# A running count marked on TensorE in layer 0, and layer 1's steps in another order, in a two-layer graph network

## The diff under test

Layer 0: a new matrix `minus_same` holds −2^19 on its diagonal, and `before` becomes `before_or_same`, the same matrix with +2^19 on its diagonal. PE's `rank` for a group adds 2^19 to the count of the edge's own bucket, and takes it away again, by one more matmul, when the next group comes. All counts are below 2^19, so the own bucket's is the largest of a row. `pick_rank` and the product are gone: `place` takes the maximum over the buckets straight from `ps_rank`, and ACT's two copies subtract 2^19 by a bias (`Identity` in place of `Copy`). PE now waits for `position_ready` in place of `rank_read`. In DVE's list `place` stands where `pick_rank` stood.

Layer 1: PE's list begins with `read_window` and then has `weights_first`, which was the other way round. ACT's list begins with `low` (lag 7, was 5), `middle` (lag 5, was 4, and stood near the end) and `high`. DVE's `without_middle` has lag 4, was 3.

```diff
+                nc.vector.tensor_scalar(minus_same[:], diff_i[:], 0.0, -MARK, ALU.is_equal, ALU.mult)
+                nc.vector.memset(minus_mark[:], -MARK)
+                nc.vector.drain()
+                nc.vector.tensor_tensor(before_or_same[:], before_or_same[:], minus_same[:], ALU.subtract)
...
-                        need(pe, rank_read, n)
+                        need(pe, position_ready, n)
...
+                            nc.tensor.matmul(ps_rank[:, 0:G * HALF], minus_same[:], of_group((u - 1) % U),
+                                             start=False, stop=True, skip_group_check=True)
-                        nc.tensor.matmul(ps_rank[:, 0:G * HALF], before[:], of_group(u),
+                        nc.tensor.matmul(ps_rank[:, 0:G * HALF], before_or_same[:], of_group(u),
...
-                        pipelined(pe, [(1, weights_first), (0, read_window), (1, weights_second), (OFFSET * U + 5, sum_block)])
+                        pipelined(pe, [(0, read_window), (1, weights_first), (1, weights_second), (OFFSET * U + 5, sum_block)])
...
-                            nc.scalar.activation(dest[:, u, :], position[:, u, :], ACT.Copy).then_inc(dest_ready, 1)
-                            nc.scalar.activation(of_tiles, position[:, u, :], ACT.Copy).then_inc(dest_ready, 1)
+                            nc.scalar.activation(dest[:, u, :], position[:, u, :], ACT.Identity, bias=minus_mark[:]).then_inc(dest_ready, 1)
+                            nc.scalar.activation(of_tiles, position[:, u, :], ACT.Identity, bias=minus_mark[:]).then_inc(dest_ready, 1)
...
-                        pipelined(act, [(5, low), (4, high), (0, find_reads), (0, take_rows), (after + 3, relative), (4, address),
-                                        (after + 3, measure), (4, middle), (after + 4, find_which)])
+                        pipelined(act, [(7, low), (5, middle), (4, high), (0, find_reads), (0, take_rows), (after + 3, relative), (4, address),
+                                        (after + 3, measure), (after + 4, find_which)])
...
-                    def pick_rank(turn, u):
-                        n = turn * U + u
-                        need(dve, ranked, n + 1)
-                        nc.vector.tensor_tensor(rank_prod[:, RING[u]], ps_rank[:, 0:G * HALF].rearrange("p (g b) -> p g b", g=G),
-                                                member[:, u], ALU.mult).then_inc(rank_read, 1)
...
-                        nc.vector.reduce_sum(position[:, u, :], rank_prod[:, RING[u]], AX.X).then_inc(position_ready, 1)
+                        nc.vector.reduce_max(position[:, u, :], ps_rank[:, 0:G * HALF].rearrange("p (g b) -> p g b", g=G),
+                                             AX.X).then_inc(position_ready, 1)
...
-                                        (1, multiply_second), (0, find_member), (1, pick_rank), (3, without_high), (2, reduce), (1, place)])
+                                        (1, multiply_second), (0, find_member), (1, place), (3, without_high), (2, reduce)])
-                        pipelined(dve, [(after + 6, add_block), (0, along_products), (3, without_middle), (0, along_sums), (1, reduce),
+                        pipelined(dve, [(after + 6, add_block), (0, along_products), (4, without_middle), (0, along_sums), (1, reduce),
```

More of the change, by code:

```diff
@@ L68 @@
 TALLY = 100
+MARK = float(2 ** 19)
 RING = (0, 1, 2, 0, 1)
@@ L199, in build @@
         entry_code = sb("entry_code", [P, ENTRIES])
-        before = sb("before", [P, P], BF16)
+        before_or_same = sb("before_or_same", [P, P], BF16)
+        minus_same = sb("minus_same", [P, P], BF16)
+        minus_mark = sb("minus_mark", [P, 1])
         not_before = sb("not_before", [P, P], BF16)
@@ L345, in _ @@
                 nc.vector.tensor_scalar(eye[:], diff_i[0:F0, 0:F0], 0.0, None, ALU.is_equal)
-                nc.vector.tensor_scalar(before[:], diff_i[:], 0.0, None, ALU.is_gt)
+                nc.vector.tensor_scalar(before_or_same[:], diff_i[:], 0.0, None, ALU.is_gt)
+                nc.vector.tensor_scalar(minus_same[:], diff_i[:], 0.0, -MARK, ALU.is_equal, ALU.mult)
+                nc.vector.memset(minus_mark[:], -MARK)
+                nc.vector.drain()
+                nc.vector.tensor_tensor(before_or_same[:], before_or_same[:], minus_same[:], ALU.subtract)
                 nc.vector.tensor_scalar(not_before[:], diff_i[:], 0.0, None, ALU.is_le)
@@ L605, in pass_semaphores @@
             ranked = named("ranked", (0,))
-            rank_read = named("rank_read", (0,))
             position_ready = named("position_ready", (0,))
@@ L635, in pass_semaphores @@
             return (scattered, ways_in, high_ready, rest_ready, middle_ready, low_rest_ready, payload_ready, member_ready,
-                    ranked, rank_read, position_ready, dst_back, in_ready, rows_ready, hidden_out, added, preset, hid_mm, hid_ready, w_done, mult_done,
+                    ranked, position_ready, dst_back, in_ready, rows_ready, hidden_out, added, preset, hid_mm, hid_ready, w_done, mult_done,
                     same_ready, msg_ready, summed, sums_taken, dest_ready, shifted, offset_ready, turned, filled,
@@ L640, in edge_pass @@
         def edge_pass(layer, windowed, semaphores, table_rows=None):
-            (_, _, _, _, _, _, _, _, _, _, _, dst_back, in_ready, rows_ready, hidden_out, added, preset, hid_mm, hid_ready, w_done, mult_done,
+            (_, _, _, _, _, _, _, _, _, _, dst_back, in_ready, rows_ready, hidden_out, added, preset, hid_mm, hid_ready, w_done, mult_done,
              same_ready, msg_ready, summed, sums_taken, dest_ready, shifted, offset_ready, turned, filled,
@@ L1066, in conv_pass @@
             (scattered, ways_in, high_ready, rest_ready, middle_ready, low_rest_ready, payload_ready, member_ready,
-             ranked, rank_read, position_ready, _, in_ready, _, hidden_out, _, preset, hid_mm, hid_ready, w_done, mult_done,
+             ranked, position_ready, _, in_ready, _, hidden_out, _, preset, hid_mm, hid_ready, w_done, mult_done,
              _, msg_ready, _, _, dest_ready, _, _, turned, filled,
@@ L1114, in conv_pass @@
                     member = sb(name("member"), [P, U, G, HALF], BF16, on=st)
-                    rank_prod = sb(name("rank_prod"), [P, max(RING) + 1, G, HALF], on=st)
                     position = sb(name("position"), [P, U, G], on=st)
@@ L1470, in find_member, with place @@
                                                 ALU.is_equal).then_inc(member_ready, 1)
-                    def pick_rank(turn, u):
+                    def place(turn, u):
                         n = turn * U + u
                         need(dve, ranked, n + 1)
-                        nc.vector.tensor_tensor(rank_prod[:, RING[u]], ps_rank[:, 0:G * HALF].rearrange("p (g b) -> p g b", g=G),
-                                                member[:, u], ALU.mult).then_inc(rank_read, 1)
-                    def place(turn, u):
-                        n = turn * U + u
-                        need(dve, rank_read, n + 1)
                         need(dve, dest_ready, dests * (n - U + 1))
-                        nc.vector.reduce_sum(position[:, u, :], rank_prod[:, RING[u]], AX.X).then_inc(position_ready, 1)
+                        nc.vector.reduce_max(position[:, u, :], ps_rank[:, 0:G * HALF].rearrange("p (g b) -> p g b", g=G),
+                                             AX.X).then_inc(position_ready, 1)
                     def find_which(turn, u):
```

## The program it belongs to

```python
w = relu(edge_attr @ w1 + b1) @ w2 + b2          # one matrix for each edge
msg_s = einsum('ei,eij->ej', x[dst], wa) * inv
msg_v = einsum('ei,eij,ec->ejc', x[dst], wb, sh1) * inv
out = segment_sum(msg, src, N) / maximum(count, 1)
# batch norm, then the second convolution on s0 and v0:
path_a = einsum('ei,eij->ej', s0[dst], wa)
path_b = einsum('eic,ec,eij->ej', v0[dst], sh1, wb) / sqrt(3)
node1 = segment_sum((path_a + path_b) * c, src, N) / maximum(count, 1)
# then x = layernorm(x + bn(node1)), and a relational layer that sums over dst
```

## Baseline

| | us |
|---|---|
| median of 3 runs | 14038.48 (14037.4 to 14041.89) |
| the profiled execution | 14039.53 |
| its span in the trace | 14037.7 |
| layer 0: stage A, stage B | 374 to 1240, 1240 to 4663 |
| layer 1: stage A, stage B | 5180 to 6040, 6040 to 9664 |

### One profiled run, no edit

One profiled execution on the slowest core, in us unless ns is written; L12 is line 12 of the kernel. 1 busy time (PEld: TensorE's weight loads), 2 busy tenths in 40 slices (PEclk: granted clock), 3 DMA queues, 4 the chain that ended last, 5 costly groups with the idle time before them and its releaser, 6 DMA issues. The chain is left out here.

```text
span 14037.7 us, 332519 instructions
## 1 busy us (share of the span) xinstructions
PE 9682.2 (69%) x70369; PEld 5690.5 (41%) x70370; DVE 10947.9 (78%) x24695; ACT 7266.7 (52%) x20881; POOL 9021.0 (64%) x9389
## 2 busy tenths in 40 slices
PE   2888787877778437766666666664377777777776
PEld 2545555555555324444444444443223333333332
DVE  7888999999999666677777777777677777777776
ACT  0656777777777534455555555555433333333332
POOL 0777766666666217776666666663277777777775
PEclk9999999999999668788888888886688888888887
DMA  1333333334333223333333333332122222222221
GB/s 73 91 87 98 103 102 103 102 102 103 103 103 102 63 60 62 61 67 63 65 64 64 65 63 64 65 65 48 41 40 40 40 40 40 40 40 40 40 40 31
DMA packets 1487782, 942.28 MB, mean 67 GB/s; under 512 B 780995, under 2 KB 1395115, under 8 KB 1486267
## 3 DMA queue, kind: packets, MB, share of 16 engines
q1 hardware_dynamic: 1187672, 796.44, 25.0%
q0 software_dynamic: 300000, 144.60, 5.8%
HBM read 729.67 MB, written 210.18 MB: 67 GB/s over the span
## 5 line engine op out<-in xcount | busy, mean ns | idle before, releaser
L1192 POOL DMA_INDIRECT sorted<-payload_1w,dest_1w x3125 | 3007.3, 962 | 1504.1 <-issue 926.6
L1192 POOL DMA_INDIRECT sorted<-payload_0w,dest_0w x3125 | 3033.9, 971 | 1302.3 <-issue 823.4
L761 POOL DMA_INDIRECT rows_2w<-x_tab,idx_2w x3125 | 2956.6, 946 | 1337.0 <-issue 952.4
L1237 PE MATMUL ps_w_1w<-w_sb,hid_1w 128*128 128x320 f32 x6250 | 2534.3, 547 | 1036.0 <-DVE prod_1w L1423 1034.8
L810 PE MATMUL ps_w_2w<-rel_parts,onehot_2w 128*128 128x272 bf16 x9375 | 1907.1, 321 | 1024.7 <-DVE prod_2w L1005 964.9
L1237 PE MATMUL ps_w_0w<-w_sb,hid_0w 128*128 128x320 f32 x6250 | 2051.4, 460 | 339.9 <-DVE prod_0w L1423 268.2
L1237 PEld LDWEIGHTS ps_w_1w<-w_sb,hid_1w 128*128 128x128 f32 x6250 | 1342.9, 233 | 1635.5 <-DVE prod_1w L1423 1170.8
L871 ACT ACTIVATE in_window_2w<-distance_2w,ones 128x640 f32<-128x640 f32 x625 | 517.3, 828 | 2317.0 <-PE ps_sum_2w L826 2316.9
L1005 DVE TENSOR_TENSOR prod_2w<-ps_w_2w,rows_2w 128x544 f32<-128x544 f32 x1250 | 1030.9, 862 | 607.0 <-DMA rows_2w<-x_tab,idx_2w 593.9
L810 PEld LDWEIGHTS ps_w_2w<-rel_parts,onehot_2w 128*128 128x128 bf16 x9375 | 722.0, 105 | 1910.7 <-DVE prod_2w L1005 1099.9
L826 PE MATMUL ps_sum_2w<-in_window_2w,msg_2w 128*32 128x128 f32 x6250 | 1425.1, 315 | 4.5 <-DVE msg_2w L1041 4.5
(11 more groups left out here) (301 smaller groups left out, 15390.7 us busy)
## 6 DMA issues: line engine op xcount, KB each, us to landing
got_0w<-sorted SPq DMA_DIRECT2D x875, 120.0 KB, 2.0
targets_0w<-short SPq DMA_DIRECT2D x625, 160.0 KB
targets_1w<-short SPq DMA_DIRECT2D x625, 160.0 KB
types_2w<-short SPq DMA_DIRECT2D x625, 160.0 KB
feat_0w<-eaT SPq DMA_DIRECT2D x625, 120.0 KB
hidden<-hid_0w SPq DMA_DIRECT2D x625, 120.0 KB
hid_1w<-hidden SPq DMA_DIRECT2D x625, 120.0 KB
got_1w<-sorted SPq DMA_DIRECT2D x875, 65.0 KB, 1.8
```

What stands on the lines that cost most here:

```text
L761: nc.gpsimd.indirect_dma_start(out=rows[:, u, g, :], out_offset=None, in_=table, in_offset=bass.IndirectOffsetOnAxis(ap=idx[:, u, frm, g:g ...
L1192: nc.gpsimd.indirect_dma_start(out=table, out_offset=bass.IndirectOffsetOnAxis(ap=dest[:, u, g:g + 1], axis=0), in_=payload[:, u, g, :], i ...
L1237: mm = nc.tensor.matmul(ps_w[:, g, 0:W], hid[:, u, g * P:(g + 1) * P], w2_sb[:, layer, :], start=True, stop=True)
```

## Measured

The kernel now needs 4.8% less time.

The changed kernel takes 13360.57 us (median of 4 runs, 13358.47 to 13362.19) against 14040.18 us before (4 runs): a ratio of 0.9516, interval 0.9499 to 0.9532. The profiled execution has a span of 13357.1 us where it was 14037.7: 680.6 us less.

What follows compares the result with a forecast made beforehand. VectorE was taken to bound layer 0's stage B, a loop of waits layer 1's, GpSimd both stages A. 14,039.5 - 494 (layer 1) - 189 (layer 0) + 1 = 13,357, less 1.05: 13,356 us; range 13,240 to 13,620 us.

Steps and rivals of the forecast that it cites:

- the forecast's own range: 13,280 to 13,510 us: layer 1 at 6.31 to 6.6 us a group, layer 0 gaining 130 to 202 us.
- What bounds the stages: GpSimd bounds both stages A at 6.31 to 6.35 us a group, VectorE layer 0's stage B, waits layer 1's.
- The loop of one slot in layer 1: Layer 1's stage B: ScalarE's middle, behind take_rows, read_window, weights_first and multiply_first, holds VectorE's without_middle; 1.52 us a group goes.
- 6.40 us, 0.09 above the floor: Layer 1's stage B at 6.40 us a group after the change, bounds 6.30 and 6.85; gain 494 us.
- the three things that I put there: Layer 1, stage B: weights wait for the window (no cost), later summing (1.5 us a turn), two-slot payload buffers.
- the second rival: Layer 1's wait returns at TensorE's window: 7.1 us a group, 13,698 us; sign, over 0.5 us on reads; chance 0.06.
- GpSimd slower beside a denser VectorE: GpSimd's scatters lengthen with VectorE's load by 8 ns; in layer 1 that would add 20 us, inside the 0.09 us.
- Layer 0, VectorE's term: Layer 0, stage B: product 404 and sum 396 ns removed, maximum 413 added; 387 ns a group, 189 us gained.
- The maximum from PSUM: Layer 0, VectorE's added maximum over 245 elements: 413 ns from the rows, bounds 386 and 679; the skill gave 461.
- TensorE's cover of 0.18 us: Layer 0: TensorE's 0.84 us wait for VectorE's adds shrinks by 0.39 and by the added matmul's 0.27, to 0.18.
- ScalarE's 0.40 us: Layer 0: of ScalarE's 0.98 us wait for VectorE, 0.40 us a group stays after 0.39 and 0.19 are taken.
- the first rival: TensorE's clock becomes layer 1's bound, nine tenths low: 6.85 us a group, gain 274 us, 13,576 us; chance 0.13.

Runs made afterwards that it cites:

- dve_extra: The changed kernel with one more VectorE comparison of 245 elements in each group of layer 0; 13556.51 us, ratio 0.9651.
- pe_extra: The changed kernel with one more TensorE matmul of 245 columns, by zeros, in each rank of layer 0; 13364.80 us, ratio 0.9516.
- l1_lags: The changed kernel with TensorE's list of layer 1 as before, weights_first ahead of read_window; 13362.22 us, ratio 0.9513.

## Looking back

### Why the prediction came out, point by point

The time was forecast at 13,356 us and measured at 13,360.6. That it is so close is luck, since the errors of its terms nearly cancel: layer 0 was put 34 us too high (189 against 155.4), layer 1 18 us too low (494 against 511.8), and 13 us came from elsewhere. The lower end of the forecast's own range, 13,280, does not come out of the terms named for it; 14,039.5 - 538 - 202 gives 13,299.

- *What bounds the stages.* Shown for the changed kernel. GpSimd's floor of 6.31 us in stage A came back in stage B as 6.36 us, and an instruction added to GpSimd cost both stages of layer 1 the same 0.21 us a group. That VectorE bounds layer 0 is shown by `dve_extra` (all of an added instruction is paid) with `pe_extra` (none of it).
- *The loop of one slot in layer 1.* Shown, and by more than the change itself: each of three ways to loosen it (the window first, the lags and places, two lags alone) takes the pace to 6.44, 6.36 and 6.36 us. The prediction's chain had five links, and it did not say that cutting one of them brings nearly all or all of it, which is what the runs show for the two that were cut. One more slot between `middle` and `without_middle`, with `low` behind it, would have done.
- *6.40 us, 0.09 above the floor.* Measured 6.36. Of the three things that I put there, the wait at the window is real: 405.2 / 314.6 = 1.29 us a group on TensorE, where the prediction said that `reads` is ready a slot early and costs nothing. It costs no time, but not for that reason: `l1_lags`, without the window first, has the same pace. My reading, not tested by itself, is that ScalarE is held until scatters have landed (314.5 us) while GpSimd is busy, so that what waits there waits for GpSimd. Of the sign named for the second rival, over 0.5 us a group with a pace above 6.6, only the first half came. None of the three things is needed for the 0.04 us above the floor that were measured. The scatters themselves grew, from 652.20 / 681 = 958 ns in stage A to 2362.65 / 2445 = 966 ns in stage B, and five times that is 0.04 us.
- *GpSimd slower beside a denser VectorE.* The scatter in layer 1's stage B went from 963 to 966 ns, 3 ns where the rule's share had been put at 8. In layer 0's it went from 972 to 2399.29 / 2444 = 982 ns, with VectorE at 95% before and after. So the prediction's "the scatters are the same" does not hold there: with the gap of 0.305 us the floor of layer 0's stage B is some 6.43 us, not 6.35.
- *Layer 0, VectorE's term.* This is the step that failed: 404 + 396 - 413 = 387 ns, where 318 were measured (155.4 us / 489). Its mechanism was right; the size was taken from durations. An instruction's duration overlaps with the next one's start, and a full queue is paid start to start, as the experiment with the added instruction shows. Before, `rank_prod` started 0.32 us behind `member`, and what came next 0.32 us behind `rank_prod`; the duration of 0.40 was never what the queue paid. Here are VectorE's rows of the kernel before in layer 0's stage B, the old sum with what follows it last:

```profile
3002.02 0.40 DVE L1468 TENSOR_TENSOR member_0w<-half,bucket 128x245 bf16<-128x245 bf16 x1
3002.34 0.40 DVE L1475 TENSOR_TENSOR rank_prod_0w<-ps_rank_0w,member_0w 128x245 f32<-128x245 f32 x1
3002.66 0.28 DVE L1455 TENSOR_TENSOR rest_0w<-msg_0w,payload_0w 128x140 f32<-128x140 f32 x1
...
3004.60 0.39 DVE L1482 TENSOR_REDUCE position_0w<-rank_prod_0w 128x5 f32<-128x245 f32 x1
3004.92 0.31 DVE L1499 TENSOR_TENSOR sums_0w<-ps_block_0w,sums_0w 128x170 f32 x1
```

  The two that went and the one that came (in the rows of `dve_extra` above) cost 0.32 each, so one instruction's 0.32 us went. The busy time says the same: (3255.40 / 488.6) - (3101.62 / 488.8) = 0.32 us. The Trainium skill has the rule (Perfetto Trace Analysis, Optimizing Scalar/DVE Operations): the profiled time of a Scalar or Vector instruction is longer than the time for which it keeps the engine busy, since the half in which the write is acknowledged overlaps with the next instruction. The rows agree, with 0.08 us of overlap.
- *The maximum from PSUM.* 402 ns (row below), inside the bounds 386 to 679. The estimate from the rows was 413, and the measurement lies between it and SBUF's 396. The estimate from the 120 and 58 cycles of the Trainium skill (VectorE: DVE Perf Modes, the section on the TRN2 errata) was 461 ns, and the trace does not agree with it. It made next to no difference: by starts the maximum from PSUM costs 0.32 us like the sum from SBUF.

  The views of single tiles of the changed kernel, with the added matmul and ScalarE's copy with a bias, which answer to the earlier trace rows:

```profile
L1484 DVE TENSOR_REDUCE position_0w<-ps_rank_0w x625: 394/402/415, 357.9 to 4480.9; 128x5 f32<-128x245 f32 x157
...
L1268 PE MATMUL ps_rank_0w<-member_0w,minus_same x624: 267/268/410, 362.1 to 4478.3; 128*128 128x245 bf16 x156
...
L1357 ACT ACTIVATE dest_0w<-position_0w,minus_mark x625: 282/290/296, 370.8 to 4489.7; 128x5 int32<-128x5 f32 x157
```

- *TensorE's cover of 0.18 us.* Too small by far. 166.9 + 142.6 = 309.5 us in 299 groups is 1.03 us. I had counted only the wait at the summing and left out the one at the products, and I had taken 0.27 us for the matmul where it keeps TensorE for 0.11. The kernel before, 2000 to 4000 us, has the line that I left out:

```profile
PE ps_w_0w L1237 <- DVE prod_0w L1423: 151.2, 265, 1.0
```

  `pe_extra` shows that the cover holds.
- *ScalarE's 0.40 us.* 231.4 / 299 = 0.77 us of its wait for VectorE stayed. The bias costs 0.09 us a copy as forecast (290 against 198 ns).
- *The clock.* 0.86 in layer 1's stage B where it was 0.85: it hardly moved with the denser work, and the first rival fell.

What stays open: the 15 us by which layer 1's old order ran faster behind the new layer 0, why a scatter in layer 0's stage B lasts 982 ns, and the 16.5 us behind layer 1's last scatter. That stretch is 4362 to 4378 us long in the kernels above, none of which touches layer 2, without a pattern that I could tie to a cause.

### What to carry to other kernels

Look for a stage that already runs at the pace of the engine which can't be made faster (here a stage without the summing): it says how far the others can fall at most. Layer 1's stage B came within 1% of it; layer 0's stayed 5% above, as VectorE was next there. Where no engine is full, write out the loop of waits with the slot of each step; one more slot between two steps of the same group may open it, and more than one link can do (here two lags brought all, the window first 474 of 512 us), so try the cheapest first. Price an instruction on a full queue by the distance between starts, not by its length, and count every wait of an engine before you call its cover thin.

### What the hardware showed that was not expected

A GpSimd memset that lasts 0.33 us cost 0.21 us a group, since part of it lay in the 0.30 us that follow each indirect DMA anyway. A matmul of 245 columns that lasts 0.27 us kept TensorE for 0.11 us, at a granted clock of 1.00. And a maximum from PSUM (402 ns for 245 elements) took only 6 ns more than the sum of as many from SBUF (396 ns).
